# Row loads issued by ScalarE's program, look-ups three groups ahead, and small first groups in a graph kernel's last stage

**Trace summary.** How to read it: one execution, slowest core, us unless ns; L and a number is a source line. 1 busy time by engine, 2 the same in 40 slices (tenths; PEclk the granted TensorE clock), 3 DMA queues, 4 the chain that set the end, 5 groups by cost and what they waited for, 6 DMA issues and landing times. The chain is left out here.

```text
span 1414.6 us, 20348 instructions
## 1 busy us (share of the span) xinstructions
PE 1172.4 (83%) x5820; PEld 781.9 (55%) x5820; DVE 985.1 (70%) x2628; ACT 723.2 (51%) x1978; POOL 877.4 (62%) x811
## 2 busy tenths in 40 slices
PE   0499879999999599899999699999999688349770
PEld 0266646767667456556666455555556565238550
DVE  5877546666666469799998577666674787679760
ACT  0246656667768547677787722222223487314330
POOL 6778777777777787777730277750001777407775
PEclk9889989999999889999999899999999799559995
DMA  6387788878786446677774322221221232103321
GB/s 158 79 260 222 178 140 203 251 226 256 205 200 186 127 139 188 180 218 220 217 224 151 115 52 63 67 58 51 51 58 53 74 107 90 57 22 94 101 65 34
DMA packets 192228, 192.46 MB, mean 136 GB/s; under 512 B 30489, under 2 KB 153279, under 8 KB 191878
## 3 DMA queue, kind: packets, MB, share of 16 engines
q1 hardware_dynamic: 163406, 168.20, 41.5%
q0 software_dynamic: 25184, 21.18, 6.3%
q10 hardware_dynamic: 3528, 1.77, 0.6%
HBM read 142.58 MB, written 66.19 MB: 148 GB/s over the span
## 5 line engine op out<-in xcount | busy, mean ns | idle before, releaser
L557 POOL DMA_INDIRECT G<-l_d,slot_i x98 | 102.5, 1045 | 176.4 <-issue 176.4
L759 PE MATMUL BK<-CBM,V 128*128 128x512 f32 (+1 forms) x400 | 181.0, 596 | 0.5 <-DVE CBM L1276 0.5
L557 POOL DMA_INDIRECT G<-y_d,slot_i x98 | 114.2, 1165 | 105.8 <-issue 105.8
L751 PE MATMUL BK<-CBM,V 128*128 128x512 f32 (+1 forms) x400 | 172.3, 584 | 0.0
L1276 DVE TENSOR_TENSOR CBM<-CBM,EW 128x2048 f32<-128x2048 f32 (+1 forms) x50 | 112.4, 2248 | 69.8 <-ACT EW L962 69.6
L677 PEld LDWEIGHTS BK<-KC,pT 128*128 128x128 f32 x782 | 108.6, 201 | 75.2 <-issue 65.1
L618 POOL DMA_INDIRECT out<-CBM,lead_i x98 | 98.3, 1003 | 82.3 <-ACT CBM L1065 52.8
L1319 DVE TENSOR_TENSOR_SCAN EW<-FLG,EW,BK 128x512 f32<-128x512 uint8 x96 | 120.5, 1255 | 40.1 <-PE BK L751 25.5
L677 PE MATMUL BK<-KC,pT 128*128 128x129 f32 x782 | 117.2, 288 | 31.7 <-DVE Z L1253 31.4
L1295 DVE SCALAR_TENSOR_TENSOR CBM<-TYP,EW 128x512 f32<-128x512 uint8 (+1 forms) x200 | 122.9, 677 | 27.8 <-PE BK L751 26.9
L588 POOL DMA_INDIRECT slot_i<-sm_d,src_i x98 | 115.4, 1178 | 31.5 <-issue 29.6
(11 more groups left out here) (316 smaller groups left out, 2560.4 us busy)
## 6 DMA issues: line engine op xcount, KB each, us to landing
CBM<-cb_d SPq DMA_DIRECT2D x48, 1024.0 KB, 7.0
XB<-in_x SPq DMA_DIRECT2D x130, 192.0 KB
out<-Z SPq DMA_DIRECT2D x130, 192.0 KB, 2.0
xs_d<-G SPq DMA_DIRECT2D x24, 256.0 KB, 7.4
hT_d<-EW SPq DMA_DIRECT2D x24, 256.0 KB
h_d<-EW SPq DMA_DIRECT2D x24, 256.0 KB
EW<-hT_d SPq DMA_DIRECT2D x24, 256.0 KB, 4.1
EW<-xs_d SPq DMA_DIRECT2D x24, 256.0 KB, 7.2
```

The lines of the kernel that those rows point to most:

```text
L557: g_.indirect_dma_start(out=to[:, t, :], out_offset=None, in_=table, in_offset=bass.IndirectOffsetOnAxis(ap=idx[:, t:t + 1], axis=0), boun ...
L751: last = nc.tensor.matmul(u, V[2][:, r * D:(r + 1) * D], TYPED[q % 3][:, r % B * 512:r % B * 512 + c], start=False, stop=(r == R - 1))
L759: last = nc.tensor.matmul(u, V[l][:, b * D:(b + 1) * D], cb[:, b, :], start=False, stop=(b == B - 1))
```

**Starting point.**

- time, median of 3 runs: 1419.25 us (1418.69 to 1424.22)
- profiled execution, its time and its span: 1416.34 us, 1414.6 us
- PE (TensorE matmul) busy: 1172.4 us (83%)
- DVE (VectorE) busy: 985.1 us (70%)
- ACT (ScalarE) busy: 723.2 us (51%)
- POOL (GpSimd) busy: 877.4 us (62%)

**Computes.**

```python
edge_index = jnp.stack([src, dst])
x = _layernorm(x + _L0_gnn_ref(x, ..., src, dst, edge_type_8))
x = _layernorm(x + _L1_gnn_ref(x, edge_index, edge_type_8, ...))

# _L0_gnn_ref
h = node_feat @ W_emb + b_emb
for l in range(2):
    W = jnp.einsum('rb,bdf->rdf', w_coe[l], bases[l])
    T = jnp.einsum('nd,rdf->rnf', h, W)
    msg = T[etype, src] * norm
    h = segment_sum(msg, dst) + h @ self_loop[l]
    h = relu(batch_norm(h))

# _L1_gnn_ref
h = rgcn(x)      # per relation: mean of x[src] over dst, @ W_r; + x @ root + bias1
# GAT: 4 heads of 32, softmax over the edges into a node and its self loop
xl = h @ gat_w
alpha = leaky_relu(a_src[s2] + a_dst[d2])
ea = exp(alpha - segment_max(alpha)[d2])
out = segment_sum(xl[s2] * (ea / segment_sum(ea)[d2]), d2) + gat_bias
```

**Modification.** The loads of the dense path's blocks, except the first three, are issued by ScalarE's program right after its wait for the transposes that free their buffer; before, SyncE's program issued them in its own order. The look-ups run three groups ahead of the gathers, not six. The last stage's 98 tiles are cut into 27 groups, beginning with 1, 1 and 2 tiles, not into 25 that begin with 4. In the softmax, the sum of the denominator becomes one operation that also takes the maximum with 1e-30.

```diff
-    GRP = [[(t, min(4, T - t)) for t in range(0, T, 4)]] * 4
+    GRP = [[(t, min(4, T - t)) for t in range(0, T, 4)]] * 3
+    GRP.append([(0, 1), (1, 1), (2, 2)] + [(t, min(4, T - t)) for t in range(4, T, 4)])
...
-        EARLY = 6
+        EARLY = 3
...
+        def load_x(eng, q):
+            y = q % XRING
+            if q == NSUB:
+                eng.dma_start(XB[y][:, 0:D], x[N - P:N, :]).then_inc(x_loaded[y], 16)
+            else:
+                eng.dma_start(XB[y][:, :], x[0:NT * P, :].rearrange("(p j) d -> p (j d)", p=P)[:, q * SW:(q + 1) * SW]
+                              ).then_inc(x_loaded[y], 16)
...
             def dense(k):
-                if (a := sub(k, 1)) and a[0] + XRING <= NSUB:
-                    q, _, _ = a
-                    sp.wait_ge(x_transposed, q + 1)
-                    load_x(q + XRING)
...
                 if (a := sub(k, 2)):
                     q, y, n = a
                     act.wait_ge(x_transposed, q + 1)
+                    if q + XRING <= NSUB:
+                        load_x(act, q + XRING)
                     if q >= 3:
                         act.wait_ge(p_ready, q - 2)
                     nc.scalar.activation(xT[q % 3][:, 0:n * D], BK[4][:, 0:n * D], ACT.Identity, ...)
...
-            link(nc.vector.tensor_tensor(FM, FM, SF, ALU.add))
+            link(nc.vector.scalar_tensor_tensor(out=FM, in0=FM, scalar=1.0e-30, in1=SF, op0=ALU.max, op1=ALU.add))
```

More of the change, by code:

```diff
@@ L361, in _ @@
             sp.dma_start(ei[T - 1:T, 3 * P:3 * P + TAIL - 1], dst[LE + 1:E].unsqueeze(0)).then_inc(edges_loaded, 16)
-            xv = x[0:NT * P, :].rearrange("(p j) d -> p (j d)", p=P)
             ov = out[0:NT * P, :].rearrange("(p j) d -> p (j d)", p=P)
[L366 to L371, removed]
             def dense(k):
-                if (a := sub(k, 1)) and a[0] + XRING <= NSUB:
-                    q, _, _ = a
-                    sp.wait_ge(x_transposed, q + 1)
-                    load_x(q + XRING)
                 if (a := sub(k, -4)):
@@ L386, in _ @@
             for q in range(XRING):
-                load_x(q)
+                load_x(sp, q)
             sp.wait_ge(blocks_zeroed, 1)
```

**Outcome.** Faster: a run takes 1.4% less time than it did.

The kernel after takes 1400.45 us, the median of 4 runs (1399.75 to 1401.08), against 1418.97 us before: ratio 0.9861, 95% interval 0.9837 to 0.9885. It is 18.5 us faster, about 4 either way.

A forecast was written before the change was run, and what follows sets the result against it. Up to about 800 us TensorE's stream was taken as the path, with GpSimd's look-ups setting its 18.4 us gap before layer 1. Sum: 1419.25 - 12 - 1 + 4 = 1410 us, range 1402 to 1421.

The forecast's parts named there:

- wait for layer 0's table: Before layer 1's first gather: the table, sent off at 456.18 us and landing near 462, holds GpSimd, free at 458.8, until then.
- Which engine held the start: Between layers 0 and 1: GpSimd's look-ups set TensorE's 18.4 us wait for h rows, of which about 6 stay.
- The size, 12 us: Start of layer 1: three groups looked up first let the gathers start 12 us earlier, carried through to the end: -12.
- Moving 12 look-ups into layer 1 costs nothing: Inside layer 1: GpSimd needs 10.4 us a group against TensorE's pace of about 13, so the moved look-ups cost nothing.
- Row loads on ScalarE, +4 us: Dense steps: 128 issues of 0.50 us, up to 64 us of ScalarE's time, which is full in back-to-back steps: +4.
- Small first groups, -1 us: Last stage: first scatter about 5 us before 1275.97, four-tile groups behind no sooner, little gain from tile 4 on: -1.
- The edit of the softmax sum: Softmax denominator: the edit was counted as nothing.

**Why the kernel got faster, and why the forecast was too small.**

**The cause.** GpSimd's program looked up six groups of slots before it issued the first gather of layer 1. Each look-up holds it for 1.3 us, and TensorE was waiting for those first rows. With three groups first, 12 issues fewer stand ahead of the gather, which is 15.6 us. With only that number changed (and the softmax operation, 0.69 us either way) the kernel went from 1418.44 to 1403.47 us (ratio 0.9908), 15.0 of the 18.5 us. Setting it to twelve added 24 issues, 31.2 us of them, and cost 30.8 us. In both directions the start of layer 1 moved by the issues, and the end moved with it.

The look-ups begin at a slightly different time in each execution, so the clearest count runs from the first look-up to the first y gather, which opens layer 2. It is 355.2, 356.1 and 357.5 us in the three profiles with six groups first, 340.4, 341.2 and 341.2 with three, and 386.3 with twelve. Twelve issues fewer are 15.3 us on average, 24 more are 30.0.

GpSimd had no slack ahead of this point. In all eight profiles, from its first gather near 21 us to the last h gather, it waited only the 0.3 us between issues and, once, 1.9 to 6.4 us for its last scatter of slot numbers (into sm_d) to land. So TensorE's being quicker in layer 0 brought the first gather no earlier: with the row loads alone moved to ScalarE it came at 475.2 us, against 474.4 before.

The forecast was 1410 us, and the kernel took 1400.45. Two steps of it failed: it charged 4 us for the row loads, where the runs show no cost, and it let a wait for layer 0's table cut the 15.6 us of the look-ups to 12, where no run shows that wait.

**Which engine held the start: right.** The forecast read TensorE's wait for the first h rows (18.4 us) together with look-ups issued back to back up to the first gather, and put the gain there. That was the right place. But it expected about 6 us of that wait to stay, and in the kernel after 13.3 stayed: TensorE also reached the wait 10.0 us sooner (at 463.2 us, not 473.2), with its 12.0 us of waits for row blocks in layer 0 gone. The length of a wait is not the gain when both sides of it move.

**The size, 12 us: too small, because a wait was forecast that did not come.** The forecast let the first gather wait for the table of layer 0 until about 462 us, and so counted 12 of the 15.6 us. It took the table's last store from one profile (sent off at 456.18 us) and gave it about 6 us to land. The 456.18 is the latest of all eight profiles. The store went off at 450.9, 450.9 and 451.0 us in the three others that leave the row loads with SyncE, and at 445.3 to 448.5 in the four with the loads on ScalarE. The 6 us are shown by no run: no profile has a landing time for this store, only that it had landed by the first gather, 9.4 us after it was sent in the closest case (look-ups two ahead). In no run did the gather wait for it: GpSimd went from its last look-up to the first gather with its usual 0.30 us between. The term should have been about 15, a miss of 3 us.

**Moving 12 look-ups into layer 1 costs nothing: right, with little to spare.** By the forecast GpSimd needs 10.4 us for a group there and TensorE about 13. With three groups ahead the lead of the first gather reached the end. With two ahead the time stayed at 1403.11 us: the first gather was 2.6 us earlier, and between 500 and 740 us TensorE waited 13.5 us for rows of layer 1, where it had waited 8.8. Whether a small gain is left there the times can't tell.

**Row loads on ScalarE, +4 us: wrong, and the largest miss.** They cost nothing that could be measured, so the term was 4 to 6 us too high. Moved alone they gave 1416.26 us against 1418.44 (ratio 0.9982, interval 0.9967 to 0.9998). With the look-ups three ahead the kernel took 1403.20 us with them and 1403.47 us without. The forecast charged 0.50 us an issue to an engine that it called full between layers 0 and 1. The timeline of the kernel after in that stretch shows the issues beside the running activations (start, duration):

```profile
453.05 0.30 ACT L906 ACTIVATE small<-small,eps 128x3 f32<-128x3 f32 x1 [0.23 <-DVE small L1234]
453.06 0.33 ACTq L359 DMA_DIRECT2D XB<-in_x  x1
453.25 0.51 ACT L910 ACTIVATE p<-pT 128x384 f32<-128x384 f32 x1
453.67 0.56 ACT L918 ACTIVATE xT<-BK,b1p 128x384 f32<-128x384 f32 x1
...
456.46 0.34 ACTq L359 DMA_DIRECT2D XB<-in_x  x1
...
457.07 0.56 ACT L918 ACTIVATE xT<-BK,b1p 128x384 f32<-128x384 f32 x1
```

The first issue takes 0.33 us, and activations are running during all of it; the second lies the same way. A dense step is 3.40 us from copy to copy, and between 449.80 and 453.20 us in the profile of before it was 3.40 too.

The loads did do something, which the forecast missed: TensorE's wait for row blocks, most of it in layer 0 (over the whole run 6.0 to 12.0 us in the four profiles with the loads on SyncE, 12.0 before), was gone in every kernel that had them on ScalarE. TensorE ended layer 0 sooner and waited longer for the h rows: with the loads alone 28.7 us against 18.4. The gain fell on the engine that was already ahead, so at most about 2 us of it reached the end. The Trainium skill, page "DMA: Bandwidth & Descriptors", section "Queues, rings and completion order", says that SyncE and ScalarE each own a row of rings of their own on the same 16 DMA engines. The traces agree on the separate queue: the packets of the second hardware queue rose from 3528 to 21960. That the loads had come late because of SyncE's own queue, and not for another reason, is not shown.

**Small first groups, -1 us: a little small.** The forecast's picture was right in kind: the first scatter comes much sooner, and GpSimd then waits between the small groups. But it said that the four-tile groups behind come hardly sooner. They come 2.8 us sooner, counted from the last l gather. The first scan shows one part of why. It needs the first group to be through VectorE and TensorE, and VectorE stood idle ahead of it 2.67 us for four tiles (before, first fence) but 0.91 us for one (after, second fence):

```profile
1265.37 1.22 DVE L1319 TENSOR_TENSOR_SCAN EW<-FLG,BK 128x512 f32<-128x512 uint8 x1 [2.67 <-PE BK L874]
```

```profile
1247.90 0.42 DVE L1318 TENSOR_TENSOR_SCAN EW<-FLG,BK 128x128 f32<-128x128 uint8 x1 [0.91 <-PE BK L871]
```

From the last l gather's start to the end it is 192.8 us before, 191.0 us with only the small groups, and 190.3 us in the whole change: 1.8 to 2.5 us. By time alone the small groups measured 0.9993 (0.9978 to 1.0008), which settles nothing. The traces show them: in the six profiles without small groups that stretch is 192.5 to 194.1 us. The whole change took 1400.45 us where the one without small groups took 1403.20, though the two were timed in different rounds.

**The sum.** The forecast had -12 - 1 + 4 = -9. Measured apart they are -15.0 (look-ups; -13.0 by their ratio of 0.9908), 0 to -2.2 (row loads) and, by the trace, about -2 (small groups), which is -17 to -19 by the medians against the -18.5 of the whole. The edit of the softmax sum was never run by itself. The forecast gave it nothing, and its one operation took 0.691 us before and 0.693 us after.

**What to carry to other kernels.**

Where one program issues both the preparation for a stage and the stage's first transfers, count the issues ahead of the first one that somebody waits for, multiply by the time of an issue, and read whether the path moves one for one. Prefetch depth has a price at the start and a price inside the stage: here it was 1.3 us an issue down to three groups, and at two the waits inside the stage grew by 4.7 us and the time showed no further gain. Before work is moved off an engine, see which engine holds the end of that stage: here the row loads helped TensorE, which only waited longer for GpSimd. Before a bound is taken from a single event of a single profile, ask how far that event moves from one execution to the next; here it moved by 5 us with the same engine issuing it, more than the term that rested on it was wrong by.

**What the runs showed of the hardware.**

- An indirect DMA of one tile (128 rows) held GpSimd for 1.3 us, 1.0 busy and 0.3 between, for gathers, look-ups and scatters alike.
- ScalarE's program issued a DMA of 192 KB in 0.33 us while ScalarE was executing activations, and 128 of them left the time unchanged (1403.20 against 1403.47 us). SyncE's own issue of the same load took 0.50 us at 456.67 us in the profile of before.
- An issue of SyncE's can take far longer than usual. In the kernel after, a small load took 5.28 us to issue, where the median of the 25 like it is 0.43; on SyncE the longest row load took 1.99 us in the profile of before, and on ScalarE none took over 0.35:

```profile
169.60 5.28 SPq L454 DMA_DIRECT2D ATT<-ch_d  x1
```

GpSimd was scattering slot numbers into sm_d at that time (30 issues between 159 and 200 us). Whether those scatters cause it was not tried.
- The time that the last scatter into sm_d took to land changed between executions: GpSimd waited 1.9 us for it in one profile and 4.3 to 6.4 us in the seven others. Together with the start of that scatter (437.4 to 441.4 us) this puts the start of the look-ups between 443.1 and 447.4 us, and so shifts the first gather.
